# Tile offsets in registers, an earlier route, weights carried in the row, and blanks written later, in a two-layer decoder

## The edit

It does five things. In both mixtures, all tile offsets are loaded into TensorE registers once, and each use copies a register. In the top-2 mixture the steps of the route come earlier. There the routing weight goes into column E + 1 of the scattered row, is read back with the rows, and multiplies the product of the two hidden halves; the last additions carry no weight any more. These additions are made on two tiles at once. The blanks are written by the first attention's stage, behind its loads, and no longer by the stage before it.

```diff
@@ -117,7 +117,7 @@
     ident_step, ident_ready = s.sem("ident_step"), s.sem("ident_ready")
     transposed, evacuated = s.sem("ctx_transposed"), s.sem("ctx_evacuated")
     made, high_done = s.sem("made"), s.sem("ctx_high")
-    blank_gpsimd, blank_sync = slots_blank(nc, R, s, (R.top2_slots, R.hash_slots))
+    blank_gpsimd = slots_blank(nc, R, s)
 
     banks = [(b, k, q) for b in range(B) for q in range(CT // 4) for k in range(KE)]
 
@@ -129,7 +129,6 @@
         for b in range(B):
             sp.dma_start(ctx_tok[:, b * CT:(b + 1) * CT, :],
                          A["ctx_1024"][b].rearrange("(t p) e -> p t e", p=P)).then_inc(ctx_in[b], 16)
-        blank_sync(sp)
         sp.wait_ge(w_in, 16)
 
     def gpsimd_before(pool):
@@ -609,6 +608,8 @@
                         load(gr + G)
                     if window and gr + AHEAD < GR:
                         place(gr + AHEAD)
+                if yat:
+                    blank_slots(sp, R)
 
             @block.gpsimd
             def _(pool):
@@ -1296,27 +1297,28 @@
 HASH_TILES = 22
 
 
-def slots_blank(nc, R, s, both):
-
-    T = max(slots.T for slots in both)
+def slots_blank(nc, R, s):
+
+    T = TOP2_TILES
     blank_i = s.sb("blank_i", [P, T, ROW - E], I32)
     numbered = s.sem("blank_numbered")
-    made = s.sem("blank_made")
 
     def gpsimd(pool):
-        nc.gpsimd.memset(R.blank[:, :], 0.0).then_inc(made, 1)
+        nc.gpsimd.memset(R.blank[:, :], 0.0).then_inc(R.blank_made, 1)
         nc.gpsimd.iota(blank_i[:, :, :], pattern=[[P, T], [0, ROW - E]], base=2 * N, channel_multiplier=1)\
             .then_inc(numbered, 1)
         pool.wait_ge(numbered, 1)
-        nc.gpsimd.tensor_copy(R.blank_f[:, :, :], blank_i[:, :, :]).then_inc(made, 1)
-
-    def sync(sp):
-        sp.wait_ge(made, 2)
-        for slots in both:
-            rows = slots.sorted.rearrange("(t p) c -> p t c", p=P)
-            sp.dma_start(rows[:, :, 0:E], R.blank[:, :].unsqueeze(1).broadcast_to([P, slots.T, E])).then_inc(R.blanked, 16)
-            sp.dma_start(rows[:, :, E:ROW], R.blank_f[:, 0:slots.T, :]).then_inc(R.blanked, 16)
-    return gpsimd, sync
+        nc.gpsimd.tensor_copy(R.blank_f[:, :, :], blank_i[:, :, :]).then_inc(R.blank_made, 1)
+    return gpsimd
+
+
+def blank_slots(sp, R):
+
+    sp.wait_ge(R.blank_made, 2)
+    for slots in (R.top2_slots, R.hash_slots):
+        rows = slots.sorted.rearrange("(t p) c -> p t c", p=P)
+        sp.dma_start(rows[:, :, 0:E], R.blank[:, :].unsqueeze(1).broadcast_to([P, slots.T, E])).then_inc(R.blanked, 16)
+        sp.dma_start(rows[:, :, E:ROW], R.blank_f[:, 0:slots.T, :]).then_inc(R.blanked, 16)
 
 
 def experts_hash(nc, A, R, store):
@@ -1571,10 +1573,13 @@
                     last.then_inc(down_mm, 1)
                 places = {}
 
+                pe.wait_ge(hot_ready, 1)
+                at_of = [pe.alloc_register(f"g_at{t}") for t in range(T)]
+                pe.load(at_of, cell_at[0:1, 0:T])
+
                 def place(g, odd):
                     t = 2 * steps[g][1] + odd
-                    places[g, t] = pe.value_load(cell_at[0:1, t:t + 1], min_val=0, max_val=(NE - 1) * CELL)
-                pe.wait_ge(hot_ready, 1)
+                    places[g, t] = pe.snap(at_of[t], min_val=0, max_val=(NE - 1) * CELL)
                 place(0, 0)
                 place(0, 1)
                 turn_rows(0)
@@ -1587,6 +1592,8 @@
                         turn(g - 1)
                     if g >= 2:
                         second(g - 2)
+                for reg in at_of:
+                    pe.free_register(reg)
 
             @block.scalar
             def _(act):
@@ -1841,7 +1848,7 @@
                 .rearrange("p (i t c) -> p i t c", i=RING, c=ROW)
             act_t, h = s.sb("act_t", [P, 2, 2 * CH]), s.sb("h", [P, 2, 2 * CH])
             hT_h, hT_l = (s.sb(f"hT_{n}", [P, 2, 2 * P], FP32R) for n in "hl")
-            ids = s.sb("ids", [P, 2 * NP], U32)
+            ids, row_w = s.sb("ids", [P, 2 * NP], U32), s.sb("row_w", [P, 2 * NP])
 
             e, top = s.sb("e", [P, NT, NE]), s.sb("top", [P, NT, NE])
             idx, idxf = s.sb("idx", [P, NT, NE], U32), s.sb("idxf", [P, NT, NE])
@@ -1923,7 +1930,7 @@
                     for j in range(2):
                         nc.gpsimd.tensor_copy(send[:, j, :, 0:E], R.xn[:, :, :]).then_inc(payload, 1)
                     low_cell(5)
-                    pool.wait_ge(payload, 4)
+                    pool.wait_ge(payload, 5)
                     pool.wait_ge(placed, 1)
                     pool.wait_ge(R.blanked, 64)
                     for j in range(2):
@@ -1934,7 +1941,7 @@
                                 in_=send[:, j, t, :], in_offset=None).then_inc(sent, 16)
                     for n in range(7, len(cells), 2):
                         low_cell(n)
-                    pool.wait_ge(ids_ready, NP)
+                    pool.wait_ge(ids_ready, 2 * NP)
                     for i in range(NP):
                         pool.wait_ge(summed, NT // 2 + (PHASES - 1) * NP + i + 1)
                         for t in tiles_of(i):
@@ -2012,7 +2019,7 @@
                             if i == 0:
                                 cells_ready(f)
                             first(g, range(2 * i, 2 * i + 2), own_h, own_l, lambda t: place_of(f) * CELL, none)
-                        if g == 6:
+                        if g == 3:
                             pe.wait_ge(consts, N_CONST)
                             pe.wait_ge(masked, 1)
                             nc.tensor.matmul(xt[0][:, 0:(NT + 1) * NE], upper[:, :],
@@ -2036,11 +2043,14 @@
                     always = lambda t: True
                     places = {}
 
+                    pe.wait_ge(kinds_ready, 1)
+                    at_of = [pe.alloc_register(f"f_at{t}") for t in range(T)]
+                    pe.load(at_of, cell_at[0:1, 0:T])
+
                     def place_at(r, odd):
                         t = 2 * steps[r][1] + odd
                         if r < len(steps) and t < T:
-                            places[r, t] = pe.value_load(cell_at[0:1, t:t + 1], min_val=0, max_val=(NE - 1) * CELL)
-                    pe.wait_ge(kinds_ready, 1)
+                            places[r, t] = pe.snap(at_of[t], min_val=0, max_val=(NE - 1) * CELL)
                     place_at(0, 0)
                     place_at(0, 1)
                     pe.wait_ge(placed, 1)
@@ -2095,7 +2107,7 @@
                     def load_rows(i):
                         if i >= RING:
                             act.wait_ge(xs_low, i - RING + 1)
-                            act.wait_ge(ids_ready, i - RING + 1)
+                            act.wait_ge(ids_ready, 2 * (i - RING) + 2)
                         for t in tiles_of(i):
                             act.dma_start(rows[:, i % RING, t % 2, :], slots.sorted[t * P:(t + 1) * P, :])\
                                 .then_inc(rows_in[i % RING], 16)
@@ -2158,6 +2170,16 @@
                         flat = lambda b: b[:, g % 2, 0:n * CH].rearrange("p (t c) -> p t c", c=CH)
                         v.tensor_tensor(flat(h), flat(act_t), up_part, ALU.mult).then_inc(h_done, 1)
 
+                    def weighted(g, tiles):
+                        dve.wait_ge(act_done, g + 1)
+                        dve.wait_ge(tp_mm, g - 1)
+                        for t in tiles:
+                            part = slice(t % 2 * CH, (t % 2 + 1) * CH)
+                            last = v.scalar_tensor_tensor(
+                                out=h[:, g % 2, part], in0=act_t[:, g % 2, part], scalar=row_w[:, t:t + 1],
+                                in1=up[g % 2][:, (2 * (t % 2) + 1) * CH:(2 * (t % 2) + 2) * CH], op0=ALU.mult, op1=ALU.mult)
+                        last.then_inc(h_done, 1)
+
                     def low(g, n):
                         dve.wait_ge(hT_high, g + 1)
                         v.tensor_tensor(hT_l[:, g % 2, 0:n * P], tp[g % 2][:, 0:n * P],
@@ -2193,7 +2215,10 @@
                         link(v.tensor_tensor(col[:, :, :], top[:, :, 0:1], top[:, :, 1:2], ALU.add))
                         link(v.tensor_scalar_add(col[:, :, :], col[:, :, :], 1e-20))
                         link(v.reciprocal(col[:, :, :], col[:, :, :]))
-                        link(v.tensor_tensor(top[:, :, :], top[:, :, :], bc(col[:, :, :]), ALU.mult))
+                        both = col[:, :, 0].unsqueeze(1).broadcast_to([P, 2, NT])
+                        dve.wait_ge(payload, 4)
+                        v.tensor_tensor(send[:, :, :, E + 1], top[:, :, 0:2].rearrange("p t j -> p j t"), both, ALU.mult)\
+                            .then_inc(payload, 1)
 
                     def spans():
                         dve.wait_ge(ranked, 1)
@@ -2223,6 +2248,8 @@
                         n = len(tiles_of(i))
                         dve.wait_ge(rows_in[i % RING], 16 * (i // RING * 2 + n))
                         v.tensor_copy(ids[:, 2 * i:2 * i + n], rows[:, i % RING, 0:n, E]).then_inc(ids_ready, 1)
```

(34 more changed lines are left out.)

## The computation

```python
def _L0_ffn_ref(x, gate_w, w_gate, w_up, w_down, ws_gate, ws_up, ws_down):   # x: [1024, 256]
    scores = jax.nn.softmax(x @ gate_w, axis=-1)                              # 8 experts
    topk_w, topk_idx = jax.lax.top_k(scores, 2)
    topk_w = topk_w / (jnp.sum(topk_w, axis=-1, keepdims=True) + 1e-20)
    w_per_expert = jnp.einsum('nke,nk->ne', jax.nn.one_hot(topk_idx, 8), topk_w)
    y = 0
    for e in range(8):
        hid = jax.nn.silu(x @ w_gate[e]) * (x @ w_up[e])                      # 512 wide
        y = y + w_per_expert[:, e:e + 1] * (hid @ w_down[e])
    return y + jax.nn.silu(x @ ws_gate) * (x @ ws_up) @ ws_down

def _L1_ffn_ref(x, W1, b1, W2, b2):
    h = jnp.mod(x[:, :2].sum(axis=1).astype(jnp.int32), 8)                    # two experts by a hash
    sel = jnp.stack([h, jnp.mod(h + 1, 8)], axis=1)
    for e in range(8):                                                        # 1024 wide
        y = jnp.maximum(x @ W1[e] + b1[e], 0.0) @ W2[e] + b2[e]
        acc = acc + (jnp.any(sel == e, axis=1) / 2)[:, None] * y
    return acc

x = x + _L0_attn_ref(_layernorm(x), ...)
x = x + _L0_xattn_ref(_layernorm(x), ctx_1024, ...)
x = x + _L0_ffn_ref(_layernorm(x), ...)
x = x + _L1_attn_ref(_layernorm(x), ...)
x = x + _L1_xattn_ref(_layernorm(x), ctx_1024, ...)
x = x + _L1_ffn_ref(_layernorm(x), ...)
```

## The kernel as it stood

| what | value |
|---|---|
| median of 3 runs | 1593.03 us (1592.32 to 1596.22) |
| profiled execution, its own time | 1592.3 us |
| its span | 1590.6 us |
| TensorE matmuls, busy | 1212.7 us (76%) |
| VectorE, busy | 955.4 us (60%) |
| ScalarE, busy | 704.2 us (44%) |
| GpSimd, busy | 448.9 us (28%) |
| first routed matmul of the top-2 mixture | 672.38 us |
| busy TensorE from 672 to 832 us (routed part, top-2) | 140.96 us, granted clock 0.95 |
| busy TensorE from 1392 to 1570 us (hash mixture) | 172.56 us, granted clock 0.98 |
| last additions of the top-2 mixture (L2297, VectorE) | 844.61 to 853.06 us |

### Profiler output for the unedited kernel

The page is one execution under the profiler, slowest core; times in us unless marked ns, Lnnn a source line. Parts: engine busy times, 40 slices in busy tenths (PEclk is TensorE's granted clock), DMA queues, the critical chain, the costliest instruction groups (busy, mean ns, idle before and its releaser), DMA issues. The chain is left out here.

```text
span 1590.6 us, 21852 instructions
## 1 busy us (share of the span) xinstructions
PE 1212.7 (76%) x7228; PEld 776.3 (49%) x7228; DVE 955.4 (60%) x1731; ACT 704.2 (44%) x962; POOL 448.9 (28%) x386
## 2 busy tenths in 40 slices
PE   3736776759999959598882459758999997189995
PEld 2600004602223229577772447546555553179995
DVE  4936775758887625365546657357677672455563
ACT  3159993306665644243322114444555342444441
POOL 1320000350111122501252423522555464530014
PEclk8757667859999987799995869969999999589998
DMA  9242001441130002322223323010000000442324
GB/s 253 53 132 52 20 0 30 150 93 30 31 60 1 1 26 76 124 77 82 80 90 96 97 63 82 2 54 1 1 1 1 1 1 1 151 138 94 107 81 139
DMA packets 94146, 102.23 MB, mean 64 GB/s; under 512 B 15449, under 2 KB 83946, under 8 KB 93274
## 3 DMA queue, kind: packets, MB, share of 16 engines
q1 hardware_dynamic: 85978, 84.69, 19.5%
q0 software_dynamic: 4752, 13.09, 2.4%
q10 hardware_dynamic: 3312, 3.06, 0.7%
HBM read 72.47 MB, written 28.21 MB: 63 GB/s over the span
## 5 line engine op out<-in xcount | busy, mean ns | idle before, releaser
L811 DVE TENSOR_REDUCE xaa_mx<-xaa_side 128x1 f32<-128x512 f32 x256 | 157.8, 681 | 39.8 <-PE xaa_side L671 38.7
L749 ACT ACTIVATE xaa_probs<-xaa_sc 128x1024 f32<-128x1024 f32 x128 | 127.4, 1022 | 112.4 <-PE xaa_sc L693 112.1
L1037 POOL TENSOR_TENSOR c_total<-c_total,c_probs 128x1024 f32<-128x1024 f32 x48 | 117.2, 2442 | 73.4 <-ACT c_probs L1166 72.1
L826 DVE SCALAR_TENSOR_TENSOR yaa_probs<-yaa_sc,yaa_lnb 128x1024 f32<-128x1024 f32 x64 | 78.0, 1223 | 60.9 <-ACT yaa_lnb L759 60.9
L671 PE MATMUL xaa_side<-xa_kst,xa_qst 96*128 96x512 bf16 x256 | 103.0, 419 | 11.5 <-DVE xaa_mx L811 5.8
L1166 ACT ACTIVATE c_probs<-c_sc 128x1024 f32<-128x1024 f32 x64 | 65.5, 1023 | 95.0 <-PE c_sc L1095 94.6
L693 PE MATMUL yaa_sc<-ya_qst,ya_kst 96*128 96x512 bf16 x128 | 55.7, 533 | 65.1 <-DVE yaa_probs L826 44.9
L693 PE MATMUL xaa_sc<-xa_qst,xa_kst 98*128 98x512 bf16 x256 | 91.7, 387 | 16.6 <-issue 14.5
L1200 DVE TENSOR_REDUCE c_mx<-c_side 128x1 f32<-128x512 f32 x128 | 83.6, 686 | 22.0 <-PE c_side L1063 21.9
L1949 PE MATMUL f_up<-f_cell_h,f_xs_h 128*128 x184 | 62.7, 341 | 17.5 <-issue 7.9
L759 ACT ACTIVATE yaa_lnb<-yaa_lnb,yat_peak 128x1024 f32<-128x1024 f32 x64 | 73.5, 1148 | 2.1
(11 more groups left out here) (565 smaller groups left out, 3654.0 us busy)
## 6 DMA issues: line engine op xcount, KB each, us to landing
g_raw<-in_L_ffn_W SPq DMA_DIRECT2D x64, 256.0 KB, 3.4
f_raw<-in_L_ffn_w_gate SPq DMA_DIRECT2D x32, 128.0 KB, 2.3
f_raw<-in_L_ffn_w_up SPq DMA_DIRECT2D x32, 128.0 KB, 2.4
f_raw<-in_L_ffn_w_down SPq DMA_DIRECT2D x32, 128.0 KB, 2.4
xa_k_parts<-xap_kc SPq DMA_DIRECT2D x4, 768.0 KB, 6.6
xa_kst<-xa_k_parts SPq DMA_DIRECT2D x8, 384.0 KB
xn<-f_sorted ACTq DMA_DIRECT2D x23, 130.0 KB, 2.2
f_sorted<-blank SPq DMA_DIRECT2D x1, 2944.0 KB, 22.0
```

Source lines behind the costliest of these rows:

```text
L749: nc.scalar.activation(probs[:, u % PR, 0:cols], sc[u % NS][:, 0:cols], ACT.Exp, scale=float(D) ** -0.5).then_inc(probs_ready, 1)
L811: ins = nc.vector.tensor_reduce(out=out[:, i // 2 % 4, i // 8, i % 2:i % 2 + 1], in_=ps[:, :], op=ALU.max, axis=AX.X)
L826: nc.vector.scalar_tensor_tensor(out=probs[:, u % PR, :], in0=sc[u % NS][:, :], scalar=3.0 + YAT_EPS, in1=lnb[:, u % 3, :], op0=ALU.add, o ...
L1037: nc.gpsimd.tensor_tensor(out, probs[:, (u - 1) % PR, :] if kt == 1 else out, probs[:, u % PR, :], ALU.add).then_inc(summed, 1)
```

## Expected

TensorE was taken to bound the two mixtures and to idle for other queues around them. Savings of 10 + 8.5 + 16 + 8 + 3 = 45.5 us gave 1547 us, range 1534 to 1562 us.

## Timing with the edit

Run time went down by 3.3%.

The kernel after takes 1542.73 us (median of 4 runs, 1539.12 to 1543.93), the kernel before 1592.76 us beside it: a ratio of 0.9673, 95% interval 0.9653 to 0.9694, some 50 to 52 us less.

A forecast was written before the change was run, and what follows sets the result against it.

The forecast's parts named there:

- The start: First stage: with the blanks gone it should end with VectorE's last piece at 27.3 us, about 10 us saved.
- The route: Top-2 mixture: earlier ranking and a merged step start the scatter at about 629 us instead of 637.66, saving 8.5 us.
- The offsets in the top-2 mixture: Routed steps: register copies remove pauses behind value loads, 29 us in 48 steps; less longer cell waits, net 16 us.
- The hash mixture: Hash mixture's products: offsets in registers save 8 us, with more static matmuls and smaller gaps there.
- smaller gaps: Hash mixture: the reason given, beside more static matmuls, for a saving of 8 us there.
- The end of the mixture: End of the top-2 mixture: eight additions of about 0.65 us each replace sixteen weighted ones, 3 us saved.
- The strongest way to a slower kernel: Routed steps: longer cell waits hold TensorE at the lower clock, 50 us over 25 steps, about 1598 us; slower: chance 0.02.

## Review

### Why the prediction was right, and where its terms were off

The main cause of the gain is that TensorE no longer reads and checks (tests against its bounds) a weight offset at each of its 180 uses in the two mixtures: about 29 of some 52 us. With these reads put back into the kernel after, it took 1573.3 us instead of 1542.7 (0.9857 of the kernel before instead of 0.9673), and the two routed stretches went from 139.4 and 162.4 us back to 157.9 and 177.4 us. With the offsets kept in registers as the only change to the kernel before, it took 1563.5 us instead of 1595.9. The rest is the first stage, which no longer waits for the issue of the blanks, the empty rows of the sorted buffers (12.2 us), and the earlier route, which sorts the tokens by expert (8.9 us); these two are read from the stages, and neither was run alone.

The prediction was 1547 us from five terms that add up to 45.5 us; 1542.7 us was measured, 50 us less than before. Part of the closeness is luck: the hash mixture gained 5.2 us more than forecast, and the end of the top-2 mixture 2.8 us less. Point by point:

- The start, forecast at 10 us: 12.2 us. The reason was right, the stage now ends with VectorE's work. This work also ends earlier, at 25.45 instead of 27.30 us, because the context's transposes start 0.9 us sooner (18.21 against 19.13 us) and need 5.55 us instead of 6.64 us. That the blanks' traffic had slowed the context's loads is likely (they landed 0.8 us sooner after their issue), but was not tried apart. In the first attention the blanks are covered, as forecast (the stretch took 573.3 us, before 573.9).
- The route, three shared steps earlier, forecast at 8.5 us: 8.9 us, with the scatter of the tokens starting 7.7 us earlier against the shared steps. Right.
- The offsets in the top-2 mixture, forecast at 29 us for the pauses behind the reads (0.6 us in each of 48 steps), less waits for weight cells that were to grow from 6.3 to about 16 us and some more at the lower clock, net 16 us: 18.4 us. (Read as 16 us of new waits, the words would leave 13 us and not 16.) The direction was right, and that waits would take a part back: TensorE's waits for the low parts of the cells (split expert weights) rose from 6.3 to 11.6 us and for the tokens' rows from 0.5 to 4.8 us; the granted clock of the stretch hardly moved (0.95 to 0.96).

  The mechanism was not right. The prediction took a pause behind a read for the price of that read. By the median of the later steps a step became 0.80 us shorter (3.18 to 2.38 us), which would be some 38 us in 48 steps, and 18.4 us of that were left; that the net came near is partly luck. Loads alone cost only about 7 us, checks alone 3 to 6 us, both 29 us, and the check cost the same directly behind its load, three matmuls later (1573.3 us) or a step later (1575.6 us).

  What fits all of these is a sum: TensorE's instruction stream needs its own time in each step, in parallel to the matmuls, and a step takes the longer of the two. Worked out from the steps of 3.18 us (both), 2.62 us (loads alone) and 2.53 us (checks alone), two loads are 0.65 us, two checks 0.56 us, and everything else 1.97 us (3.18 - 0.65 - 0.56), under the 2.38 us that TensorE needs. The pauses stand where the reads are, because there the stream falls behind. The sum was then tested with two checks and no load: it gives 2.9 to 3.1 us a step, and 3.00 us was measured.

  The traces show the same directly. In the kernel before, the next instruction of TensorE's sequencer starts 0.36 us after the start of a load and 0.29 us after the start of a check (medians of 180). That is 1.29 us for the two reads of a step and leaves 1.89 us for the rest. Adding two loads to the rest gives 2.61 us, measured with loads alone 2.62 (the copies are left out, as they replace about as many address operations). Adding two checks, 0.32 us each there because the copy is fused into them, gives 2.53 us, measured with checks alone 2.53. Adding two checks for each copy (0.32 and 0.25 us) gives 3.03 us, measured 3.00.
- The hash mixture, forecast at 8 us: 13.2 us. This term was mis-sized: "smaller gaps" fits the later slices, where a step fell only from 3.66 to 3.51 us. The first of its four slices, where rows are still turned, gave 8.0 us alone (from the starts of its first products, 56.0 to 48.0 us for 11 steps), the other three 5.2 us. Why the first slice gained more was not tried apart.
- The end of the mixture, forecast at 3 us: 0.2 us. The step that failed is that shorter additions would end the stage sooner by their own saving. They fell only from 8.45 to 7.0 us, as they wait 1.36 us for their loads. And with steps of 2.38 us the scatter of the results of a step's two tiles, 2.53 us on GpSimd, became the slower one; its last issue came 9.8 instead of 8.5 us behind the last routed first product. With the reads put back into the kernel after, and so with slow steps again, it came 8.7 us behind, and the end took 22.5 us, 0.7 us less than before. With fast steps and the old additions (registers alone in the kernel before) it took 24.1 us, 0.9 us more than before: the two nearly cancel.

The strongest way to a slower kernel, TensorE held at the lower clock by longer waits, did not come about: the granted clock was 0.96 of full speed from 651 to 791 us, the routed steps of the top-2 mixture.

The Trainium skill, "TensorE: Matmul & The Clock Gate", section "Part 2: What happens when you issue a matmul", says that the sequencer goes on to the next instruction as soon as it has committed a matmul to the engine. The trace of before agrees: a load of an offset starts at 767.72 us, while the last of the matmuls ahead of it in the program starts only at 768.08 us.

### What to carry to other kernels

Count an engine's instruction stream (address arithmetic, register loads, bounds checks, waits) as a resource of its own in each step, and compare its sum with the engine's busy time; the first piece taken away that brings it near or below that time gains nearly everything, and the next gains little. So removing one piece alone, or adding one alone, gives no price for it: here loads and checks cost 3 to 7 us apart and 29 us together. The trace gives the price, where it holds the start times of the sequencer's own instructions. And when a step gets faster, look at the neighbour that had been just fast enough, here the scatter of results at 1.26 us a tile.

### What the runs showed of the hardware

- A load of one offset from on-chip memory into a TensorE register is recorded with 0.30 us (the least of 180 was 0.295 us), and the sequencer's next instruction started 0.36 us after its start. A bounds check took 0.29 us so, one fused register instruction of 151 ns and an assert of 18 ns. The Trainium skill, "DMA: Bandwidth & Descriptors", section "Latency and other measured facts", gives a floor of about 600 ns for a `tensor_load`; this trace does not agree, its loads took half of that.
- One load that fills 23 registers took 2.28 us, 0.10 us a register against 0.30 us for a load of one; one that fills 22 took 2.08 us.
- The place of a check did not matter: with it three matmuls or a whole step behind its load, the step took 3.19 and 3.22 us, directly behind it 3.18 us.
- A register load whose value nothing reads was not in the executed program (21733 instructions, whether the kernel has 180 of them or none), so in an experiment that adds work the instruction count of its page should be read first.
